# Expert down projection with the activated chunk as the stationary operand, in a two-layer mixture-of-experts kernel

## What was changed

The down projection takes the activated chunk (128 hidden values by 128 slots) as the stationary operand and W2 as the moving one, so that the result has slots on partitions. This makes eight matmuls with 128 columns instead of four with 256, and a ninth and tenth of one contraction row that add the bias, from a bias row loaded by one more DMA per tile. The transposes of the result and ScalarE's copy ahead of them go, the PSUM result has two buffers, and copy and scatter of a tile come one step earlier in the loop.

```diff
-    while j < TILES + 2 * ends_run(unit):
+    while j < TILES + ends_run(unit):
...
                 if t.old(d - RING):
-                    sp.wait_ge(s_y_sb, t.done(d - RING))
+                    sp.wait_ge(s_yr_ps, t.done(d - RING))
...
+                sp.dma_start(b2_row[:, s, :], B2[layer][bass.ds(e, 1)]).then_inc(s_w[s], 16)
...
-                    if t.has(-2):
-                        scatter(t, -2)
+                    if t.has(-1):
+                        scatter(t, -1)
...
-            def copy_y(t, d):
-                s = t.slot(2, d)
-                act.wait_ge(s_y_ps, t.done(d))
-                if t.old(d - 2):
-                    act.wait_ge(s_yr_ps, t.done(d - 2))
-                act.activation(yT[:, s, :], yT_ps[:, 0:SLOTS], ACT.Identity, 
-                               bias=b_slot[:, t.slot(RING, d), CHUNKS:BIAS]) \
-                    .then_inc(s_y_sb, 1)
...
-                act.activation(yr[:, s, :, :], yr_ps[:, 0:HALVES, :], ACT.Copy).then_inc(s_yr_sb, 1)
+                act.activation(yr[:, s, :, :], yr_ps[t.slot(2, d)][:, 0:HALVES, :], ACT.Copy).then_inc(s_yr_sb, 1)
...
                     if t.has(-1):
-                        copy_y(t, -1)
-                    if t.has(-2):
-                        copy_rows(t, -2)
+                        copy_rows(t, -1)
...
             def down(t, d):
                 s = t.slot(2, d)
-                if t.old(d - 1):
-                    pe.wait_ge(s_y_sb, t.done(d - 1))
-                for c in range(CHUNKS):
-                    if c % 2 == 0:
-                        pe.wait_ge(s_h_sb, t.done(d, 2, c // 2 + 1))
-                    mm = pe.matmul(yT_ps[:, 0:SLOTS], w2s[:, t.slot(RING, d), c, :], hT[:, s, c, :],
-                                   start=(c == 0), stop=(c == CHUNKS - 1))
-                mm.then_inc(s_y_ps, 1)
-
-            def turn_y(t, d):
-                s = t.slot(2, d)
-                pe.wait_ge(s_y_sb, t.done(d))
-                if t.old(d - 1):
-                    pe.wait_ge(s_yr_sb, t.done(d - 1))
+                rows = yr_ps[s]
+                if t.old(d - 2):
+                    pe.wait_ge(s_yr_sb, t.done(d - 2))
                 for h in range(HALVES):
-                    mm = pe.transpose(yr_ps[:, h, :], yT[:, s, h * P:(h + 1) * P], ident[:])
+                    for c in range(CHUNKS):
+                        if h == 0 and c % 2 == 0:
+                            pe.wait_ge(s_h_sb, t.done(d, 2, c // 2 + 1))
+                        pe.matmul(rows[:, h, :], hT[:, s, c, h * P:(h + 1) * P], w2s[:, t.slot(RING, d), c, :],
+                                  start=(c == 0), stop=False)
+                    mm = pe.matmul(rows[:, h, :], ones_row[:], b2_row[:, t.slot(RING, d), :], start=False, stop=True)
                 mm.then_inc(s_yr_ps, 1)
...
                     if t.has(-1):
                         down(t, -1)
-                    if t.has(-2):
-                        turn_y(t, -2)
```

More of the change, by code:

```diff
@@ L290, in build @@
         hT = sb("hT", [P, 2, CHUNKS, SLOTS])
-        yT = sb("yT", [P, 2, SLOTS])
+        b2_row = sb("b2_row", [1, RING, P])
+        ones_row = sb("ones_row", [1, P])
         yr = sb("yr", [P, RING, HALVES, P])
@@ L305, in build @@
         h_ps = [ps(f"h_ps{i}", [P, 2, SLOTS]) for i in range(2)]
-        yT_ps = ps("yT_ps", [P, 512])
-        yr_ps = ps("yr_ps", [P, 4, P])
+        yr_ps = [ps(f"yr_ps{i}", [P, 4, P]) for i in range(2)]
         turn_ps = ps("turn_ps", [P, 2, 512])
@@ L343, in build @@
         s_h_sb = sem("hidden_activated")
-        s_y_ps = sem("expert_out_made")
-        s_y_sb = sem("expert_out_copied")
-        s_yr_ps = sem("out_rows_turned")
+        s_yr_ps = sem("out_rows_made")
         s_yr_sb = sem("out_rows_copied")
@@ L356, in build @@
         W2 = [L0_ffn_W2, L1_ffn_w2]
+        B2 = [L0_ffn_b2, L1_ffn_b2]
         small = [
@@ L383, in build @@
         ]
-        IDENT, CONSTS = 2, 15
+        IDENT, CONSTS = 2, 16
         BANKS = (4 * GROUPS + 3 + 5) + UNITS * (GROUPS + 2) + IMAGES * (2 * GROUPS + 2) + IMAGES * GROUPS
@@ L487, in _ @@
             pool.memset(ones[:], 1.0).then_inc(s_const, 1)
+            pool.memset(ones_row[:], 1.0).then_inc(s_const, 1)
             pool.memset(spread, 0.0).then_inc(s_const, 1)
             pool.memset(resets[:], 1.0).then_inc(s_const, 1)
-            pool.wait_ge(s_const, IDENT + 3)
+            pool.wait_ge(s_const, IDENT + 4)
             pool.affine_select(out=before[:], in_=ones[:], compare_op=ALU.is_ge, fill=0.0, base=-1,
@@ L603, in activate @@
                 if t.old(-2):
-                    act.wait_ge(s_y_ps, t.done(-2))
+                    act.wait_ge(s_yr_ps, t.done(-2))
                 func = ACT.Gelu if unit // IMAGES else ACT.Gelu_apprx_tanh
@@ L788, in up @@
                 pe.wait_ge(s_xt_sb, t.done())
-                pe.wait_ge(s_w[t.slot(RING)], t.landed(0, 3))
+                pe.wait_ge(s_w[t.slot(RING)], t.landed(0, 4))
                 for c in range(CHUNKS):
```

## What the kernel has to compute

```python
def _moe_forward(x, Wr, br, W1, b1, W2, b2):          # layer 0; layer 1 differs in the shares and the gelu
    logits = xf @ Wr.T + br                           # xf: tokens x 128
    routing = jax.nn.softmax(logits, axis=-1)
    sel_w, sel_idx = jax.lax.top_k(routing, 2)
    ...
    h = jax.nn.gelu(jnp.einsum('nd,edf->enf', xf, W1) + b1[:, None, :])
    y = jnp.einsum('enf,efd->end', h, W2) + b2[:, None, :]
    out = jnp.einsum('ne,end->nd', combine, y)

t = _to_tokens(x)
t = t + _moe_forward(_ln_t(t), ...)
```

## Where the time went without the edit

| what | value |
|---|---|
| time, median of 3 | 1156.78 us |
| the profiled execution's own time | 1164.76 us |
| its span | 1162.9 us |
| granted TensorE clock, mean over the span | 0.855 |
| PE busy | 901.8 us (78%) |
| PE weight loads busy | 768.8 us (66%) |
| ScalarE busy | 590.6 us (51%) |
| VectorE busy | 575.3 us (49%) |
| GpSimd busy | 712.4 us (61%) |
| idle of PE ahead of the transposes of x (L784), ended by the gather | 91.1 us |
| chain that ended last, by engine | PE 37%, VectorE 28%, issue 12%, GpSimd 8%, DMA 7%, ScalarE 6% |

### One profiled run, no edit

The page is one execution under the profiler, slowest core; times in us unless marked ns, Lnnn a source line. Parts: engine busy times, 40 slices in busy tenths (PEclk is TensorE's granted clock), DMA queues, the critical chain, the costliest instruction groups (busy, mean ns, idle before and its releaser), DMA issues.

```text
span 1162.9 us, 16690 instructions
## 1 busy us (share of the span) xinstructions
PE 901.8 (78%) x4125; PEld 768.8 (66%) x4125; DVE 575.3 (49%) x1250; ACT 590.6 (51%) x1682; POOL 712.4 (61%) x650
## 2 busy tenths in 40 slices
PE   5306269999988878876989399876989788898862
PEld 4206139887877767865857288765857687787752
DVE  6996840363300078999670197999570003300006
ACT  6401406574565546643664277544564465565541
POOL 3330036767577787888562657888463677777762
PEclk9555559998899989998888799999788899999995
DMA  4000405444565474544243564544234556746625
GB/s 159 0 2 1 137 22 138 134 129 121 175 178 144 137 258 122 159 121 125 71 108 106 189 200 129 151 125 114 68 114 119 158 160 219 216 149 221 149 65 213
DMA packets 102736, 154.25 MB, mean 133 GB/s; under 512 B 45480, under 2 KB 45909, under 8 KB 102160
## 3 DMA queue, kind: packets, MB, share of 16 engines
q1 hardware_dynamic: 82704, 116.22, 32.6%
q0 software_dynamic: 19968, 37.29, 12.0%
HBM read 124.00 MB, written 33.07 MB: 135 GB/s over the span
## 4 chain that ended last, share of the span: by engine, by line
PE 37%; DVE 28%; issue 12%; POOL 8%; DMA 7%; ACT 6%; SPq 1%; POOLq 0%; ACTq 0%; DVEq 0%
PE h_ps L793 13%; PE yT_ps L805 10%; PE acc_ps L768 6%; DVE state L1304 5%; DVE work L1291 5%; POOL y_rows L533 4%; DVE work L1285 4%; DMA xg<-xn_rows,g_slot 4%; POOL xg L524 3%; PE acc_ps L748 3%; PE turn_ps L731 3%; DVE tok L1254 3%; PE xT_ps L784 2%; DVE work L1298 2%; ACT work L649 2%
## 5 line engine op out<-in xcount | busy, mean ns | idle before, releaser
L533 POOL DMA_INDIRECT y_rows<-yr,s_slot x312 | 341.7, 1095 | 196.8 <-ACT yr L631 110.0
L524 POOL DMA_INDIRECT xg<-xn_rows,g_slot x312 | 332.3, 1065 | 191.7 <-ACT g_slot L591 98.9
L793 PE MATMUL h_ps<-xT,w1s 128*128 128x256 f32 x1248 | 370.1, 445 | 14.4 <-ACT hT L609 8.4
L793 PEld LDWEIGHTS h_ps<-xT,w1s 128*128 128x128 f32 x1248 | 318.4, 328 | 30.4 <-issue 16.2
L609 ACT ACTIVATE hT<-h_ps,b_slot 128x256 f32<-128x256 f32 x624 | 260.6, 472 | 109.2 <-PE h_ps L793 101.9
L805 PE MATMUL yT_ps<-hT,w2s 128*128 128x256 f32 x1248 | 301.2, 385 | 0.7 <-ACT yT L619 0.7
L805 PEld LDWEIGHTS yT_ps<-hT,w2s 128*128 128x128 f32 x1248 | 246.3, 197 | 33.7 <-ACT yT L619 1.2
L1254 DVE SCALAR_TENSOR_TENSOR tok<-work,share,tok 128x128 f32<-128x128 f32 x224 | 66.2, 368 | 377.1 <-DMA work<-y_rows 376.6
L784 PE MATMUL xT_ps<-ident,xg 128*128 128x128 f32 x312 | 66.8, 298 | 100.3 <-DMA xg<-xn_rows,g_slot 91.1
L619 ACT ACTIVATE yT<-yT_ps,b_slot 128x256 f32<-128x256 f32 x156 | 74.2, 476 | 137.7 <-PE yT_ps L805 137.7
L598 ACT ACTIVATE xT<-xT_ps 128x256 f32<-128x256 f32 x156 | 60.2, 386 | 151.8 <-PE xT_ps L784 150.6
(11 more groups left out here) (211 smaller groups left out, 788.4 us busy)
## 6 DMA issues: line engine op xcount, KB each, us to landing
w1s<-in_L_ffn_W SPq DMA_DIRECT2D x78, 256.0 KB
w2s<-in_L_ffn_W SPq DMA_DIRECT2D x78, 256.0 KB
w1s<-in_L_ffn_w SPq DMA_DIRECT2D x78, 256.0 KB
w2s<-in_L_ffn_w SPq DMA_DIRECT2D x78, 256.0 KB
work<-y_rows SPq DMA_DIRECT2D x32, 512.0 KB, 6.7
xn_rows<-work SPq DMA_DIRECT2D x16, 512.0 KB, 5.1
xg<-xn_rows,g_slot POOLq DMA_INDIRECT x312
y_rows<-yr,s_slot POOLq DMA_INDIRECT x312
```

The costliest lines, as they stand in the source:

```text
L524: pool.indirect_dma_start(xg[:, s, h, :], None, xn_rows[t.at(d)[0]], bass.IndirectOffsetOnAxis(ap=g_slot[:, s, h:h + 1], axis=0)) \
L533: pool.indirect_dma_start(y_rows[t.at(d)[0]], bass.IndirectOffsetOnAxis(ap=s_slot[:, s, h:h + 1], axis=0), yr[:, s, h, :], None, bounds_ch ...
L793: mm = pe.matmul(h_ps[c // 2][:, c % 2, :], w1s[:, t.slot(RING), c:HIDDEN:CHUNKS], xT[:, t.slot(2), :], start=True, stop=True)
```

## Expected

GpSimd was taken to pace undisturbed stretches of the tile loop (5.2 us per tile), TensorE those after interruptions. TensorE's work +24, earlier scatter -13 and ScalarE -3 summed to +8 us, predicting 1165 us, range 1138 to 1197.

## On the chip

Slower: a run takes 5.1% more time than it did.

The changed kernel takes 1218.67 us (median of 10, 1212.48 to 1223.79), against 1158.64 us for the kernel before in the same runs: the ratio is 1.0508, with a 95% interval of 1.0481 to 1.0536. The changed kernel is 5% slower. The forecast was 1165 us.

A forecast was written before the change was run, and what follows sets the result against it.

The forecast's parts named there:

- Halving the moving columns costs nothing in the down projection: Down projection on TensorE: halved instructions take 110 to 114 ns each, their stream of 128 columns just covering the weight load.
- The two bias matmuls cost like the others: Bias in the down projection: priced like the eight matmuls, 20 instructions in all, 2.28 us in place of 1.94 us.
- TensorE paces about 70 tiles and GpSimd the others: Tile loop: TensorE paces after interruptions, about 70 tiles at 0.34 us more each, +24 us; GpSimd paces undisturbed stretches.
- the forecast's credits of 16 us: Gains set against TensorE's added work: -13 us for the earlier scatter and -3 us for ScalarE's dropped copy.
- The earlier scatter gives 13 us: End of a unit: last tile's scatter one step earlier, results load earlier, a run drains one step sooner, -13 us.
- ScalarE's relief 3 us: ScalarE loses a copy of 0.47 us per tile but is rarely what is waited for, -3 us.
- A longer tile vanishes in TensorE's waits where GpSimd paces: Undisturbed tile loop: the 0.34 us per tile vanishes in the 91.1 us for which TensorE waits for gathers.
- The strongest rival on the slow side: Down projection: activated chunk's loads not hidden, some 160 ns per instruction, TensorE sets the pace, near 1230 us; no separate chance.
- a row on full-size matmuls: The kernel before's transposes, 110 ns for 128 columns with a full weight load, cited against the rival near 1230 us.

## Looking back

### Why the prediction was wrong

The main cause: each tile's two bias matmuls of one contraction row, set between matmuls of 128 rows. At every passage between 128 rows and one row, the next weight load starts 0.31 us after the one before instead of 0.11 us. With four passages per tile TensorE's tile (the time from one tile's up projection to the next) takes 5.15 us instead of 4.14 us. With the bias matmuls left out the kernel takes 1139.42 us, with the same matmuls padded with zeros to 128 rows 1161.99 us, and as changed 1218.67 us; the kernel before takes 1158.64 us. So the passages cost 57 us, and without them the change makes no difference that these runs resolve (ratio 1.0015, interval 0.9991 to 1.0039). That tie is partly one of the clock: the padded kernel's runs have a mean granted clock of 0.870, the kernel before has 0.857, and at the lower value the padded kernel would take about 1170 us (an estimate from the spread of its own ten runs). Whether the clock rises because TensorE idles less isn't shown.

Point by point:

- *Halving the moving columns costs nothing in the down projection, since 110 to 114 ns per instruction just cover the weight load.* Right: 112 ns per instruction without the bias matmuls. The Trainium skill, "TensorE: Matmul & The Clock Gate", section "LDWEIGHTS (loading the stationary operand)", gives the load as columns over 1.2, which is an estimate of 107 ns for 128 columns. This trace's pace of 111 to 112 ns is near that; the record of a single load is longer, 192 ns in the median, and overlaps the next one's.
- *The two bias matmuls cost like the others, 0.44 us for four instructions.* This is the step that failed. They cost 1.17 us (5.15 - 3.98), 0.82 us between the starts of their own rows and the next ones, and the rest in the rows beside them. The forecast took the price of a one-row instruction from rows in which all neighbours had 128 rows. The load of one row is about as long as the load of 128, in the median 184 ns against 192 ns, so the loss is not in the load's length but in when it may start. The Trainium skill, "TensorE: Matmul & The Clock Gate", section "LDWEIGHTS (loading the stationary operand)", also has the load's time go by the columns and not by the contraction rows, and the two medians agree with it. On the overlap, the Trainium skill's "TensorE: Matmul & The Clock Gate", in "Step-by-step: what each phase is for", has weight loads pulled ahead of running matmuls where the row groups (strips of 32 contraction rows) don't conflict or the load goes to the background buffer, and in "The mechanism" of Part 3 only where the row group differs. The measurement decides between them: in the kernel before, an instruction with a full weight load and only 8 moving columns takes up to 114 ns, and the stream of 128 columns is, by an estimate from the 215 ns for 256, about 107 ns; one after the other they would take some 220 ns, but with equal neighbours of 128 rows the pairs follow each other at 112 ns. So loads and streams do overlap there, and it is at a change of the rows that the load comes late. What in the array makes it wait, no run here shows.
- *TensorE paces about 70 tiles and GpSimd the others, so that a longer tile costs 70 times its growth.* Right in kind, and the size came out by luck. With the measured growth, 70 x 1.01 = 71 us less the forecast's credits of 16 us gives 1157 + 55 = 1212 us, close to the 1218.67 us measured. But the share isn't constant. Counted from the starts of the up projections, 43 of the 156 tiles of the kernel before follow each other at TensorE's own pace (within 0.05 us of 4.14 us), and 95 of the changed kernel (of 5.15 us); 70 is about the mean of the two. From the tile of 3.98 us (no bias matmuls, 1139.42 us) to 4.42 us (padded, 1161.99 us) the time grew by 51 us for each us of the tile; from there to 4.81 us (the two bias matmuls side by side, 1180.74 us) by 48; from there to 5.15 us (as changed, 1218.67 us) by 112. The tiles that run at TensorE's own pace, counted in the same way, are 36, 49, 75 and 95 in these four. The first slope is flattened by the clock, which rises from 0.857 to 0.870 there. The last tile is nearly as long as GpSimd's 5.2 us for its four indirect DMAs, so that TensorE would hardly catch up after an interruption. Its waits for gathers, the slack that is left, fit that: 107.8, 76.7, 45.1 and 32.8 us.
- *The earlier scatter gives 13 us, ScalarE's relief 3 us.* The sum was nearly right by luck, as the split was wrong: with both put back, the kernel without bias matmuls goes from 1139.42 to 1158.2 us, 19 us. With the later copy and scatter alone it was 3 us slower, not clear of noise; with ScalarE's copy put back as an unread one alone, 13 us slower, clear of it; and the later order on top of that, 6 us more, clear of it too. The forecast had ScalarE as rarely what is waited for. But in the kernel before, GpSimd waits 110.0 us for rows that ScalarE finishes, and these waits are 82.2 us without bias matmuls and again 110.0 us with the unread copy and the later order. With the unread copy alone they are 88.2 us, so where most of its 13 us sit is open.
- *A longer tile vanishes in TensorE's waits where GpSimd paces.* Right in part. From no bias matmuls to padded ones TensorE's work grows by 0.44 us in each of 156 tiles, 69 us, and the time by 23 us, while the waits for gathers shrink by 31 us. That the padded kernel ties with the kernel before, though its tile is 0.28 us longer, is no such proof, since the 19 us of the point above pay for it as well.
- *The strongest rival on the slow side, near 1230 us, with loads of the changing activated chunk not hidden behind 128 columns.* Its size was close to what came, its mechanism wrong: those loads are hidden, and those at the passages to and from the bias matmuls come late.

The range ended at 1197 us because the only way above it that was considered was set aside with a row on full-size matmuls, and the forecast never asked for a row with an operand of one partition next to one of 128.

### What to carry to other kernels

A matmul with one contraction row between float32 matmuls with 128 cost here, besides itself, two passages of 0.20 us each. Setting such matmuls side by side brought 1218.67 us down to 1180.74 us, and padding them with zeros to the neighbours' rows to 1161.99 us. Row counts between 1 and 128 were not tried. Price an operation by a row with the same neighbours, not only the same shape. And where the paces of two engines are close (here 4.1 and 5.2 us per tile), price a change by how much of the gap between them it uses up, and don't write off an engine by its busy share: an unread copy of 0.47 us per tile on ScalarE, which was busy for about half of the span, cost 13 us.

### What the runs showed of the hardware

- Float32 instructions of TensorE with 128 rows, 128 stationary and 128 moving columns follow each other at 111 to 112 ns at the full granted clock (2.4 GHz), and weight loads of one row at 108 ns among themselves.
- Between the two kinds, load to load, it is 312 ns from 128 rows to one and 305 ns back (medians over the changed kernel's trace; 945.74 to 946.05 us and 946.16 to 946.47 us are one of each).
- Sixteen instructions of 128 columns (1.79 us) took hardly longer than eight of 256 (1.73 us), although they load weights twice as often.
